# Key-weight products from whole-row transfers, and new call orders, in an eight-core attention and expert block

**Profile.** The page is one execution under the profiler, slowest core; times in us unless marked ns, Lnnn a source line. Parts: engine busy times, 40 slices in busy tenths (PEclk is TensorE's granted clock), DMA queues, the critical chain, the costliest instruction groups (busy, mean ns, idle before and its releaser), DMA issues.

```text
span 59.1 us, 2760 instructions; the slowest of 8 cores (58.0 to 59.1 us)
## 1 busy us (share of the span) xinstructions
PE 50.3 (85%) x1144; PEld 39.3 (67%) x1144; DVE 42.2 (71%) x175; ACT 39.1 (66%) x90; POOL 34.5 (58%) x48
## 2 busy tenths in 40 slices
PE   3991569997954999899999999999999999899520
PEld 2630459765814687697886969799799769886510
DVE  1923485394999999958996385548976999895850
ACT  0340084409799999899999999398099559916400
POOL 5850542607379997985392079946039986995000
PEclk9999999999999999999999999999999999999997
DMA  0468600179000470000000000000000001020001
GB/s 0 126 94 160 232 0 0 22 222 438 39 0 0 80 272 14 6 11 0 6 11 0 0 11 0 0 11 0 0 11 0 0 11 40 5 50 11 0 16 29
DMA packets 2128, 2.85 MB, mean 48 GB/s; under 512 B 1092, under 2 KB 1732, under 8 KB 1988
## 3 DMA queue, kind: packets, MB, share of 16 engines
q1 hardware_dynamic: 1584, 2.54, 14.8%
q10 hardware_dynamic: 532, 0.13, 1.0%
HBM read 2.48 MB, written 0.20 MB: 45 GB/s over the span
## 4 chain that ended last, share of the span: by engine, by line
PE 58%; ACT 11%; DVE 11%; DMA 9%; issue 4%; POOL 2%; ACTq 2%; DVEq 0%
PE ps L966 15%; PE ps L958 14%; DMA wq_in<-in_wqk 9%; PE ps L842 6%; ACT hid L401 6%; PE ps L914 4%; PE ps L891 4%; PE ps L899 3%; PE ps L924 3%; ACT gate_t L380 3%; DVE row_sum L544 2%; DVE pick L609 2%; PE ps L880 2%; POOL prob L319 2%; PE ps L808 1%
## 5 line engine op out<-in xcount | busy, mean ns | idle before, releaser
L401 ACT ACTIVATE hid<-ps,const 128x256 f32<-128x256 f32 x48 | 18.4, 499 | 3.5 <-PE ps L958 3.5
L966 PE MATMUL ps<-w_sb,hid 128*64 128x64 f32 x384 | 12.8, 223 | 0.9 <-ACT hid L401 0.9
L966 PEld LDWEIGHTS ps<-w_sb,hid 128*64 128x64 f32 x384 | 11.9, 138 | 2.0 <-ACT hid L401 1.1
L958 PE MATMUL ps<-z,w_sb 64*64 64x256 f32 x192 | 11.7, 382 | 0.0
L297 POOL TENSOR_TENSOR b_parts<-b_all,wexp 128x512 f32<-128x512 f32 x6 | 6.2, 1050 | 6.2 <-issue 5.5
L958 PEld LDWEIGHTS ps<-z,w_sb 64*64 64x64 f32 x192 | 7.1, 133 | 2.2
L314 POOL TENSOR_TENSOR score<-score,row_max 128x512 f32<-128x512 f32 x6 | 6.3, 1042 | 3.2 <-DVE row_max L540 3.2
L319 POOL TENSOR_TENSOR prob<-prob,row_inv 128x512 f32<-128x512 f32 x6 | 6.3, 1043 | 2.4 <-DVE row_inv L548 1.7
L638 DVE SCALAR_TENSOR_TENSOR x_all<-ps,wexp,x_all 128x64 f32<-128x64 f32 x20 | 4.7, 278 | 1.6 <-PE ps L966 1.3
L842 PE MATMUL ps<-z_both,wkey 64*64 64x128 f32 (+1 forms) x64 | 5.3, 463 | 0.5 <-ACT z_both L361 0.5
L367 ACT ACTIVATE keys<-ps 128x512 f32<-128x512 f32 (+1 forms) x6 | 2.9, 524 | 3.4 <-PE ps L842 3.3
(11 more groups left out here) (78 smaller groups left out, 85.9 us busy)
## 6 DMA issues: line engine op xcount, KB each, us to landing
w_sb<-in_w SPq DMA_DIRECT2D x1, 1024.0 KB, 4.8
w_sb<-in_w SPq DMA_DIRECT2D x1, 512.0 KB, 4.1
wgvo_in<-in_wgvo SPq DMA_DIRECT2D x1, 320.0 KB, 4.8
mask_bias<-in_mask SPq DMA_DIRECT2D x1, 192.0 KB, 4.3
x_all<-in_x SPq DMA_DIRECT2D x1, 128.0 KB, 4.2
out<-x_all SPq DMA_DIRECT2D x2, 64.0 KB, 1.6
x_all<-in_x SPq DMA_DIRECT2D x1, 64.0 KB, 1.9
wk_in<-in_wqk ACTq DMA_DIRECT2D x1, 64.0 KB, 4.8
```

The source lines that it names most:

```text
L401: last = a_.activation(hid[:, m, e, :], pair_of(HIDDEN, u)[:, e, GT * f:GT * f + GT], ACT.Gelu, bias=col(K_B1 + 2 * (m % BP) + e))
L958: last = t_.matmul(dst[half(b), e, GT * f:GT * f + GT], w1_sb[half(e), c:c + C], z2[half(e), g, :], start=True, stop=True)
L966: last = t_.matmul(dst[half(i), :], hid[:, 2 * u + f, e, tok], w2_sb[:, 2 * (2 * (u % EP) + f) + e, :], start=(f == 0), stop=(f == 1))
```

**Timings so far.**

- time, median of 3 runs: 61.69 us
- the profiled execution's own time: 61.43 us
- its span on the slowest core: 59.1 us (58.0 to 59.1 over the cores)
- PE busy: 50.3 us (85%)
- DVE busy: 42.2 us (71%)
- ACT busy: 39.1 us (66%)
- POOL busy: 34.5 us (58%)
- chain that ended last, by engine: PE 58%, ACT 11%, DVE 11%, DMA 9%
- PE waiting for `wq_in`: 1.9 us, once
- PE waiting for POOL's `prob`: 1.3 us, once
- PE waiting for ACT's `hid`: 0.9 us, twice

**Reference program.**

```python
# x: (1, 64, 96, 64); 8 heads of 32; 8 experts, 2 chosen for each token, 256 hidden
z = layernorm(layernorm(x)) * gamma + beta
q, k, v = z @ Wq, z @ Wk, z @ Wv                 # split into 8 heads of 32
gate = sigmoid(z @ Wg + bg)
a = softmax(q . k / sqrt(32) + mask_bias)        # over the 64 positions of a column
x = x + (gate * (a . v)) @ Wo + bo
t = layernorm(layernorm(x))
w = softmax over the top 2 of (t @ Wg2 + bg2)
x = x + sum_e w[e] * (gelu(t @ W1[e] + b1[e]) @ W2[e] + b2[e])
```

**Patch.** The key weights no longer come as the compact `wk_in` and `wq_in` (64 KB each, in pieces of 256 bytes), but as `wqk_in`, two transfers of 128 rows of 1,280 bytes (160 KB each) that bring the zeros around each head's block along. The 16 matmuls over 32 rows and 64 columns become 4 over 128 rows and 256 columns, 2 for each transfer, each of which has its own semaphore. ACT evacuates both halves, where DVE had one. The constants are issued ahead of the rest of x. On DVE the first two tiles are normalised ahead of the statistics of later tiles, and `small_weights` comes ahead of `add_bias(0)`. `TURNS`, `LAST_BANKS` and the call orders of PE, ACT and DVE are new; POOL's order is as it was.

```diff
-        wk_in = sb("wk_in", [P, 2, C])
-        wq_in = sb("wq_in", [P, 2, C])
+        wqk_in = sb("wqk_in", [P, 2, C + HB * C])
...
-        A_BANKS = (0, 1, 6, 7)
+        A_BANKS = [ps[:, 6 + b, 0:HB * C].rearrange("p (r c) -> p r c", r=HB) for b in range(2)]
...
         @block.sync
             sp.dma_start(x_all[:, 0:GP, :], x[:, 0:GP, :]).then_inc(x_loaded, 16)
+            sp.dma_start(const[:, :], consts).then_inc(const_loaded, 16)
             sp.dma_start(x_all[:, GP:TILES, :], x[:, GP:TILES, :]).then_inc(x_rest_loaded, 16)
-            sp.dma_start(const[:, :], consts).then_inc(const_loaded, 16)
...
         @block.scalar
-            act.dma_start(wk_in[:, :, :], wqk[:, :, 0:C]).then_inc(wk_loaded, 16)
-            act.dma_start(wq_in[:, :, :], own_blocks()).then_inc(wq_loaded, 16)
+            for b in range(2):
+                act.dma_start(wqk_in[:, b, :], wqk[:, b, :]).then_inc(wqk_loaded[b], 16)
...
             key_weights(0)
             z_evac(0)
+            key_weights(1)
             z_evac(1)
             key_evac(0, 0)
+            key_evac(1, 0)
             z_evac(2)
-            key_evac(1, 0)
+            gate_tanh(0)
             key_evac(2, 0)
             key_evac(2, 1)
+            val_evac(0, 0)
+            exps(0)
             z_evac(3)
-            exps(0)
-            val_evac(0, 0)
...
         @block.vector
             first_norm_stats(0)
             first_mean_variance(0)
+            first_normalised(0)
             first_norm_stats(1)
+            first_mean_variance(1)
             first_norm_stats(2)
-            first_mean_variance(1)
-            first_normalised(0)
-            key_weights(1)
+            bias_of_mask()
             first_mean_variance(2)
             first_normalised(1)
-            bias_of_mask()
             key_evac(0, 1)
+            key_evac(1, 1)
             first_normalised(2)
-            key_evac(1, 1)
+            small_weights()
             add_bias(0)
             maximum(0)
             add_bias(1)
-            small_weights()
...
             read_logits(2)
+            accumulate(5)
             choose(2)
-            accumulate(5)
             add_sums(0)
...
         @block.tensor
-                for b in range(2):
-                    for copy in range(2):
-                        for r in range(HB):
-                            rows = slice(CH * r, CH * r + CH)
-                            last = t_.matmul(ps[half(copy), A_BANKS[r], C * b:C * b + C], wk_in[rows, b, :], wq_in[rows, b, :], start=True, stop=True)
+                pe.wait_ge(wqk_loaded[b], 16)
+                for copy in range(2):
+                    last = t_.matmul(ps[C * copy:C * copy + C, 6 + b, 0:HB * C], wqk_in[:, b, 0:C], wqk_in[:, b, C:], start=True, stop=True)
                 last.then_inc(a_done, 1)
...
             warm_up(4)
-            key_weights()
+            key_weights(0)
+            key_weights(1)
             x_transpose(0)
             x_transpose(1)
             fill_keys(0)
+            fill_keys(1)
             x_transpose(2)
-            fill_keys(1)
             scores(0)
+            fill_gate(0)
             fill_keys(2)
             scores(1)
+            fill_values(0)
+            scores(2)
             x_transpose(3)
-            scores(2)
-            fill_values(0)
             fill_keys(3)
             scores(3)
             prob_transpose(0)
             scores(4)
-            fill_gate(0)
+            spread_b2()
+            prob_transpose(1)
+            scores(5)
+            fill_values(1)
             fill_gate(1)
-            prob_transpose(1)
             attend(0)
...
             hidden(6)
+            x2_transpose(2)
             hidden(7)
-            x2_transpose(2)
...
             hidden(8)
             hidden(9)
-            hidden(10)
             combine(6)
             combine(7)
+            hidden(10)
```

More of the change, by code:

```diff
@@ L55 @@
 NCONST = K_FWG + E
-KEY_W, X_T, KEY, VAL, GATE, SCORE, PROB_T, X2_T, LOGIT, HIDDEN, B2 = (
-    "key_w", "x_t", "key", "val", "gate", "score", "prob_t", "x2_t", "logit", "hidden", "b2")
+X_T, KEY, VAL, GATE, SCORE, PROB_T, X2_T, LOGIT, HIDDEN, B2 = (
+    "x_t", "key", "val", "gate", "score", "prob_t", "x2_t", "logit", "hidden", "b2")
 TURNS = (
[L64 to L70, removed]
+    (X_T, 0, 0), (X_T, 1, 1), (KEY, 0, 2), (KEY, 1, 0), (X_T, 2, 1), (SCORE, 0, 2), (GATE, 0, 0), (KEY, 2, 1),
+    (SCORE, 1, 2), (VAL, 0, 0), (SCORE, 2, 1), (X_T, 3, 2), (KEY, 3, 1), (SCORE, 3, 2), (PROB_T, 0, 0),
+    (SCORE, 4, 1), (B2, 0, 2), (PROB_T, 1, 0), (SCORE, 5, 1), (VAL, 1, 2), (GATE, 1, 0), (PROB_T, 2, 1),
+    (PROB_T, 3, 0), (GATE, 2, 2), (VAL, 2, 1), (X2_T, 0, 0), (PROB_T, 4, 2), (LOGIT, 0, 0), (HIDDEN, 0, 1),
+    (HIDDEN, 1, 0), (HIDDEN, 2, 2), (PROB_T, 5, 1), (HIDDEN, 3, 0), (X2_T, 1, 1), (LOGIT, 1, 2), (HIDDEN, 4, 1),
+    (HIDDEN, 5, 2), (HIDDEN, 6, 0), (X2_T, 2, 1), (HIDDEN, 7, 2), (LOGIT, 2, 1), (HIDDEN, 8, 0), (HIDDEN, 9, 2),
+    (HIDDEN, 10, 1), (HIDDEN, 11, 0),
 )
@@ L74 @@
 AO_BANKS = (6, 7, 6, 7, 6, 6)
-LAST_BANKS = (6, 2, 3, 4)
+LAST_BANKS = (6, 4, 5, 0)
 PIECES = ((0, 1), (1, 2), (2, 4), (4, 6))
@@ L137, in build @@
         ps = ctx.enter_context(nc.psum_tensor("ps", [P, 8, BANK], F32))
-        A_BANKS = (0, 1, 6, 7)
+        A_BANKS = [ps[:, 6 + b, 0:HB * C].rearrange("p (r c) -> p r c", r=HB) for b in range(2)]
         x_loaded, x_rest_loaded, const_loaded, wgvo_loaded = (
             sem(n) for n in ("x_loaded", "x_rest_loaded", "const_loaded", "wgvo_loaded"))
-        wk_loaded, wq_loaded = sem("wk_loaded"), sem("wq_loaded")
+        wqk_loaded = [sem(f"wqk{b}_loaded") for b in range(2)]
         mask_loaded, w1_loaded, w2_loaded, stored = (sem(n) for n in ("mask_loaded", "w1_loaded", "w2_loaded", "stored"))
@@ L147, in build @@
         a_done = sem("a_done")
-        wkey_ready = [sem(f"wkey{n}_ready") for n in range(2)]
+        wkey_ready = [sem(f"wkey{b}_ready") for b in range(2)]
         small_ready, bias_ready = sem("small_ready"), sem("bias_ready")
@@ L161, in build @@
             sem(n) for n in ("score_done", "score_added", "max_done", "sub_done", "exp_done"))
-        sum_done, inv_ready, prob_ready, probT_done, probT_read = (
-            sem(n) for n in ("sum_done", "inv_ready", "prob_ready", "probT_done", "probT_read"))
+        sum_done, inv_ready, probT_done, probT_read = (
+            sem(n) for n in ("sum_done", "inv_ready", "probT_done", "probT_read"))
+        prob_ready = [sem(f"prob{p}_ready") for p in range(TILES)]
         att_done, gate_done, oproj_done, res_done = (sem(n) for n in ("att_done", "gate_done", "oproj_done", "res_done"))
@@ L221, in readers @@
                 return [(gelu_done, 2 * i + 2)]
-            if what == KEY_W:
-                return [(wkey_ready[0], 1)]
             if what == X_T:
@@ L227, in readers, with key_columns @@
                       LOGIT: lg_ready, B2: b2_ready}[what], i + 1)]
[L229 to L237, removed]
+        def key_columns(b):
+            return wkey[:, :].rearrange("p (r b c) -> p b r c", r=HB, b=2)[:, b]
         block = ctx.enter_context(nc.Block())
@@ L318, in normalise @@
                 pr = heads(prob[:, p, :])
-                g_.tensor_tensor(pr, pr, over_keys(row_inv[:, p, :]), ALU.mult).then_inc(prob_ready, 1)
+                g_.tensor_tensor(pr, pr, over_keys(row_inv[:, p, :]), ALU.mult).then_inc(prob_ready[p], 1)
             first_rstd(0)
@@ L346, in _, with key_weights @@
             a_ = nc.scalar
-            act.dma_start(wk_in[:, :, :], wqk[:, :, 0:C]).then_inc(wk_loaded, 16)
-            act.dma_start(wq_in[:, :, :], own_blocks()).then_inc(wq_loaded, 16)
-            def key_weights(n):
-                act.wait_ge(a_done, 1)
-                a_.activation(key_columns(n), key_weights_ps(n), ACT.Copy, scale=score_scale).then_inc(wkey_ready[n], 1)
+            for b in range(2):
+                act.dma_start(wqk_in[:, b, :], wqk[:, b, :]).then_inc(wqk_loaded[b], 16)
+            def key_weights(b):
+                act.wait_ge(a_done, b + 1)
+                a_.activation(key_columns(b), A_BANKS[b], ACT.Copy, scale=score_scale).then_inc(wkey_ready[b], 1)
             def z_evac(n):
@@ L414, in _ @@
             z_evac(0)
+            key_weights(1)
             z_evac(1)
             key_evac(0, 0)
+            key_evac(1, 0)
             z_evac(2)
-            key_evac(1, 0)
+            gate_tanh(0)
             key_evac(2, 0)
             key_evac(2, 1)
+            val_evac(0, 0)
+            exps(0)
             z_evac(3)
-            exps(0)
-            val_evac(0, 0)
             val_evac(0, 1)
             exps(1)
+            key_evac(3, 1)
             key_evac(3, 0)
-            key_evac(3, 1)
             probT_evac(0)
             exps(2)
-            gate_tanh(0)
+            b2_evac()
+            probT_evac(1)
+            exps(3)
+            val_evac(1, 0)
             gate_tanh(1)
-            exps(3)
-            probT_evac(1)
-            val_evac(1, 0)
```

(86 more changed lines are left out.)

**Outcome.** The kernel now needs 4.6% less time.

The changed kernel takes 58.82 us (median of 4 runs, 58.68 to 59.18), where the kernel before took 61.61 us beside it (4 runs, 61.41 to 61.71): a ratio of 0.954, with a 95% interval of 0.949 to 0.959. It is faster by 4.6%, 2.8 us, outside the predicted range.

The account below looks back on a forecast made before the run. The prediction took the start as bound by the compact Wq transfer, then PE as nearly always busy. A start gain of 0.8 - 0.1 - 0.3 = 0.4 us, with neutral orders, gave 61.3 us, range 60.3 to 62.3.

Parts of the forecast that it names:

- the landing: At the kernel's start, the second key-weight transfer was to land at 5.6 us, 0.8 earlier than 6.4.
- the matmul rate: At the key matmuls, a shorter gap after the warm-up may bring the fast rate sooner, worth up to 1 us.
- the evacuation of both halves on ACT: At the start, ACT does both key-weight halves, the second behind the first z: about 0.3 us longer.
- The new orders: After the start, about neutral: gate before second scores costs PE time, moving small weights off the softmax chain returns 0.3 us.
- The way to the slower side: At the start, added bytes delay the second key-weight landing to 6.7 us or later: 62.2 us; slower by over 0.5%: 0.31.

**Why the prediction was wrong.**

The prediction had the direction (61.3 us, faster) and not the size: 58.82 us were measured. The main cause is the form of the key-weight transfers and products, which alone take the old kernel from 61.43 to 58.84 us. They work in two ways: the weights land earlier, and PE has its full matmul rate from the first keys on (7.2 us on the slowest core), where before the change the cores reached or regained it between 11 and 14 us. What in the new form brings the rate, the missing wait ahead of the products or their larger size, stays open: with 512-byte pieces and the small products, three of eight cores had it at the keys.

- The first wrong step is the landing. The prediction charged the new transfers by their bytes, at 66 engine-us for each MB as the other queue's long packets cost, and came to 5.6 us for the second, 0.8 us earlier than before. On the slowest core the second half had landed by 4.6 us, 1.9 us earlier than the old Wq blocks on theirs (6.43), and on the last of the eight by 5.4, where the old blocks let PE begin at 6.4 to 7.0. The keys then began 1.19 us earlier (8.41 to 7.22), where the prediction had 0.4; part of the lead in landing was lost, since the first normalised tiles of x now came last and PE waited 0.67 us for them. The prediction said that the small pieces go, and gave them no price. They were the cost: with the same bytes in half as many pieces, of 512 bytes in place of 256, and nothing else changed, the old products began at 4.58 to 5.91 us over the cores instead of 6.37 to 6.98. The prediction had the ratio before it, with 64 KB of x at 1.9 us beside 64 KB of weights at 5.03. The Trainium skill's page "DMA: Bandwidth & Descriptors", section "Specifications", puts the least size for full transfer speed at 512 bytes; by that rule 256-byte pieces are the suspect at once. The runs agree in direction: the Wk weights, 64 KB, took 2.5 to 4.8 us over the cores in pieces of 256 bytes and 2.2 to 2.7 in pieces of 512.
- The step that was mis-sized most is the matmul rate, which the prediction called a possible extra of up to 1 us. Taking the rate away from the changed kernel, by 1 warm-up product in place of 4, costs 2.0 us (60.86). Giving it to the old kernel, by 8 warm-up products, brings 1.4 us (59.96 and 60.20), with the keys starting no earlier. Of the 2.8 us the rate thus carries half to three quarters, an estimate from these two runs, and the earlier landing the rest: 0.6 us is left of the gain with 1 warm-up product (61.43 to 60.86), and 1.3 us lie between 8 warm-up products in the old kernel and the full change. The Trainium skill's page "TensorE: Matmul & The Clock Gate", section "What's actually happening", has the throttled clock as the default that activity lifts; the durations agree, with entries of one shape at 1.96 us for 16 in the slow stretch and 1.07 in the fast one.
- The prediction took the evacuation of both halves on ACT for 0.3 us of the start. The mechanism and the size were right: PE waits 0.87 us for the second evacuation, which sits behind the first z, and the keys follow the first transpose of x by 1.34 us on the slowest core, where it was 0.97 to 0.99 us on six of eight cores with DVE doing it.
- The new orders were forecast as neutral. In sum that held: the new transfers with all old orders take 58.84 us, and the full change 58.82. The parts did not: the constants ahead of the rest of x, the earlier normalise and the second evacuation on ACT together cost 0.5 us (59.37). On the slowest core PE then waited 1.40 us for the normalised rest of x, and the later orders gave it back. Which of the three costs most was not run alone. With the compact transfers kept, all the new orders together made the kernel slower, 62.25 us, ratio 1.012 (1.004 to 1.021).
- The way to the slower side, that 192 KB more on the shared engines would push the landing to 6.7 us, did not occur.

**What to carry to other kernels.**

Price a transfer by its pieces as well as its bytes: a larger transfer in whole rows can land earlier than a compact one in pieces of 256 bytes (160 KB in 3.3 us here, 64 KB in 5.03). Compare durations of one matmul shape early and late in the trace; where they differ by a factor of 2, ask what PE did before, because filling a wait of 2 us at the start with more warm-up products gave 1.4 us here, through the rate alone. Where a warm-up ends ahead of the data that it is meant for, try a longer one before moving anything else, and look at every core, since the slowest one sets the time.

**What the runs showed of the hardware.**

- The granted clock in the records can read 1.00 in a stretch in which every matmul takes nearly twice as long as later (core 1 before the change, 16 entries of 64 rows and 256 columns in 1.96 us against 1.07). The step is that between 1.2 and 2.4 GHz. The column went to 0.50 on seven cores of three kernels with products over 32 rows, and on those seven alone the key-weight products had still taken the short time (0.49 us for 32 entries) before the matmuls became slow. Where they had been slow throughout, at 0.73 or 0.74 us, it stayed at 1.00.
- A PE that is nearly always busy can stay at the half rate for long: in the kernel before, core 1 ran matmuls on tiles of 64 by 64 from 8.41 to 13.00 us, 4.59 of 4.59 us busy, and was slow throughout.
- The full rate at the first keys came on all eight profiled cores of each kernel whose products ran over 128 rows and 256 columns behind 4 warm-up products (24 cores in three kernels), and on all eight with 8 warm-up products. With products over 32 rows and 64 columns, and no wait longer than 1.3 us behind the warm-up, it came on three of eight, and for part of the first entries on a fourth; after a wait of 1.7 to 2.3 us on one of eight in the kernel before, which lost it at about 8.7 us, and after 1.4 to 2.4 us with the new orders on none for the whole of the first keys; with 1 warm-up product on none.
- Key weights in 532 packets, most of 256 bytes, reached PE later than the same bytes in 288 packets of 512 bytes: products from 6.37 to 6.98 us against 4.58 to 5.91. On the other queue 128 KB of x took 4.0 us or more on six of eight cores beside the short pieces, and on two of eight beside the longer ones. This is one profiled execution of each, and the cause of it is not shown.
